# One transposing transfer or two for the split normalised row

## The edit

The transfer of `z2_split` becomes two, each of 128 rows by 512 f16 numbers: the leading part waits for ScalarE's semaphore (`hi_done`) and for the free buffer, the remainder behind it in the queue waits for VectorE's semaphore (`lo_done`). Both count on the same landing semaphore, so the two waits on it count 32 for each tile where they counted 16.

```diff
             def transpose_z2(n):
-                sp.wait_ge(lo_done, n + 1)
-                sp.wait_ge(scores_done, n - 1)
-                sp.dma_start_transpose(z2T[:, n % 2, :, :],
-                                       z2_split[:, n % 2, :, :].rearrange("p h d -> p (h d)")).then_inc(z2_landed[n % 2], 16)
+                for h, split_done in enumerate((hi_done, lo_done)):
+                    sp.wait_ge(split_done, n + 1)
+                    if h == 0:
+                        sp.wait_ge(scores_done, n - 1)
+                    sp.dma_start_transpose(z2T[:, n % 2, h * KT:(h + 1) * KT, :],
+                                           z2_split[:, n % 2, h, :]).then_inc(z2_landed[n % 2], 16)
...
                 if n - 2 >= PE_Z2:
-                    act.wait_ge(z2_landed[par], 16 * ((n - PE_Z2) // 2))
+                    act.wait_ge(z2_landed[par], 32 * ((n - PE_Z2) // 2))
...
                 else:
-                    pe.wait_ge(z2_landed[j % 2], 16 * ((n - PE_Z2) // 2 + 1))
+                    pe.wait_ge(z2_landed[j % 2], 32 * ((n - PE_Z2) // 2 + 1))
```

## The program it belongs to

```python
# x, ctx: (4, 512, 512); gate_w: (1251, 512); gate_b: (1251,); vector_pool: (1250, 33, 512)
def layernorm(x): return (x - mean(x)) / sqrt(var(x) + 1e-5)

# stage 1: both operands rounded to fp8 e4m3 with one scale each, multiplied per batch
x = x + (fp8(layernorm(x)) @ fp8(ctx) + mask)
# stage 2: each row picks the gate with the highest score and adds that gate's vector
scores = layernorm(x) @ gate_w.T + gate_b            # (4, 512, 1251)
idx = argmax(scores, -1)
x = x + where(idx == 1250, layernorm(x), vector_pool[min(idx, 1249), 16])
```

## Where the time went without the edit

| | |
|---|---|
| median of 3 runs (lowest, highest) | 193.42 us (191.45, 193.84) |
| the profiled execution's own time | 193.04 us |
| its span in the profile | 191.2 us |
| TensorE matmul, busy | 136.2 us, 71% of the span |
| VectorE, busy | 146.3 us, 77% |
| GpSimd, busy | 119.6 us, 63% |
| ScalarE, busy | 90.4 us, 47% |
| TensorE waiting for `z2T` transfers | 3.6 us in 3 waits, the longest 2.0 us |
| `z2T` transfers, from issue to landing | 3.0 us least, 3.3 us median, 4.4 us most |

### Its profile

How to read it: one execution, slowest core, us unless ns; L and a number is a source line. 1 busy time by engine, 2 the same in 40 slices (tenths; PEclk the granted TensorE clock), 3 DMA queues, 4 the chain that set the end, 5 groups by cost and what they waited for, 6 DMA issues and landing times.

```text
span 191.2 us, 2269 instructions
## 1 busy us (share of the span) xinstructions
PE 136.2 (71%) x741; PEld 74.8 (39%) x741; DVE 146.3 (77%) x236; ACT 90.4 (47%) x124; POOL 119.6 (63%) x137
## 2 busy tenths in 40 slices
PE   0000042775687895999799899995999999999900
PEld 0000031653434343354454445543455455455500
DVE  1779899999784984699699699699876786783541
ACT  2079862999558315853655457258034214210000
POOL 3487770716987365459959969987987246244440
PEclk9999999999999699699999999999999999999995
DMA  6999999399931104203742748239536561563133
GB/s 215 330 391 387 387 386 346 85 146 197 206 69 24 31 0 110 47 11 82 191 111 68 164 101 202 74 98 135 154 82 156 147 168 44 121 165 111 37 135 106
DMA packets 32522, 28.78 MB, mean 150 GB/s; under 512 B 22171, under 2 KB 22427, under 8 KB 32510
## 3 DMA queue, kind: packets, MB, share of 16 engines
q1 hardware_dynamic: 29646, 21.30, 38.4%
q0 software_dynamic: 2864, 7.34, 17.3%
HBM read 19.19 MB, written 4.19 MB: 122 GB/s over the span
## 4 chain that ended last, share of the span: by engine, by line
PE 28%; DVE 21%; POOL 16%; ACT 12%; DMA 10%; issue 9%; SPq 2%; POOLq 0%; DVEq 0%; ACTq 0%
PE scores L992 8%; PE scores L993 8%; PE scores L994 8%; POOL qx L400 5%; DMA x_sb<-in_x 5%; DVE idx L940 4%; DVE sums L934 4%; PE prod L972 3%; DVE cmax L777 2%; DMA z2T<-gate_sb 2%; ACT qw L598 2%; POOL small L455 2%; POOL z L506 2%; ACT qw L591 2%; DVE mv_stats L739 2%
## 5 line engine op out<-in xcount | busy, mean ns | idle before, releaser
L992 PE MATMUL scores<-whi,z2T 128*128 128x512 f16 (+1 forms) x192 | 66.6, 347 | 4.8 <-DMA z2T<-gate_sb 3.6
L993 PE MATMUL scores<-wlo,z2T 128*128 128x512 f16 (+1 forms) x192 | 66.4, 346 | 0.0
L994 PE MATMUL scores<-whi,z2T 128*128 128x512 f16 (+1 forms) x192 | 66.1, 344 | 0.0
L568 ACT ACTIVATE trans<-x_sb,small 128x512 f32<-128x512 f32 x13 | 10.2, 782 | 48.5 <-POOL small L455 46.5
L506 POOL DMA_INDIRECT z<-in_L_ffn_vector_pool,pool_row x16 | 20.0, 1247 | 17.9 <-DVE pool_row L942 16.4
L992 PEld LDWEIGHTS scores<-whi,z2T 128*128 128x128 f16 x192 | 18.9, 98 | 24.4 <-DMA z2T<-gate_sb 5.4
L1002 PE MATMUL scores<-ident,gate_sb 128*128 128x128 f32 (+1 forms) x40 | 7.4, 347 | 28.3 <-DMA gate_sb<-in_L_ffn_gate_w 26.5
L934 DVE CUSTOM_DVE_ANT_0 sums<-scores,gb 128x1251 f32<-128x1251 f32 x15 | 21.8, 1454 | 5.3 <-PE scores L994 5.3
L993 PEld LDWEIGHTS scores<-wlo,z2T 128*128 128x128 f16 x192 | 19.0, 99 | 16.6 <-issue 1.1
L994 PEld LDWEIGHTS scores<-whi,z2T 128*128 128x128 f16 x192 | 18.9, 98 | 16.1 <-issue 1.4
L940 DVE FIND_INDEX8 idx<-top,sums 128x8 uint32<-128x1251 f32 x16 | 23.3, 1455 | 0.0
(11 more groups left out here) (100 smaller groups left out, 213.6 us busy)
## 6 DMA issues: line engine op xcount, KB each, us to landing
ctx_sb<-in_ctx SPq DMA_DIRECT2D x4, 1024.0 KB, 14.9
out<-x_sb SPq DMA_DIRECT2D x15, 256.0 KB, 2.3
x_sb<-in_mask_Bx1xS_ff POOLq DMA_DIRECT2D x3, 1024.0 KB, 14.6
x_sb<-in_x SPq DMA_DIRECT2D x4, 512.0 KB, 5.1
x_sb<-in_x SPq DMA_DIRECT2D x2, 1024.0 KB, 10.2
gate_sb<-in_L_ffn_gate_w SPq DMA_DIRECT2D x2, 1024.0 KB, 14.5
gb<-in_L_ffn_gate_b SPq DMA_DIRECT2D x1, 625.5 KB, 11.9
mask_sb<-in_mask_Bx1xS_ff SPq DMA_DIRECT2D x1, 256.0 KB, 11.5
```

Source lines behind the costliest of these rows:

```text
L992: pe.matmul(dst, z2lo[:, par, k, :], whi[:, k, lo:hi], start=k == 0, stop=False)
L993: pe.matmul(dst, z2hi[:, par, k, :], wlo[:, k, lo:hi], start=False, stop=False)
L994: last = pe.matmul(dst, z2hi[:, par, k, :], whi[:, k, lo:hi], start=False, stop=k == KT - 1)
```

## A guess before measuring

From about 133 us TensorE was taken to bound the kernel, released by tile 9's z2T transfer. Removing nothing there and adding 0.5 to 1.2 us to 193.4 us gave about 194.3 us, range 192.8 to 196.4 us.

## Timing with the edit

Change in run time: +2.7%.

The changed kernel takes 198.64 us, median of 4 runs (197.07 to 200.13), against 193.63 us (191.45 to 194.5) before: a ratio of 1.0269 with a 95% interval of 1.0138 to 1.04. It is slower, by about 5.0 us; whether by more than 2% the interval leaves open. Ratios and intervals leave out runs that are more than 1.5% above the fastest of the same kernel, medians do not. The profiled execution took 199.91 us, its span is 198.1 us.

A forecast was written before the change was run, and what follows sets the result against it.

The forecast's parts named there:

- The early start is worth nothing, as the queue reaches the transfer long after both halves are done: At tile 9's z2T transfer, the removable 0.69 us wait saves nothing: remainder finished at 125.04 us, SyncE's queue arrived at 128.86.
- A half holds the queue as long as the whole, 1.25 us: In SyncE's queue, each half-size transpose takes 1.25 us, two 2.50 us, against 1.27 us for one whole z2T transfer.
- The second half lands 2.5 us after its issue, so the pair about 0.5 us later than the whole: For z2T landings, two halves take 1.25 + 2.5 = 3.75 us, against 3.3 us for one whole.
- Only tile 9's landing counts in full, since the steps of VectorE and GpSimd leave TensorE slack at the earlier tiles: Tile 9's transfer releases TensorE's scores near 133 us; earlier late landings stall TensorE about a microsecond or less, with some slack.
- the sum: Whole kernel: 193.4 us plus 0.5 to 1.2 us from tile 9's later landing, about 194.3 us.
- Slower, if the five tiles behind fp8 transposes each lose a full issue, 199.5 us: Tiles 4, 6, 7, 9 and 11 lose 5 x 1.25 = 6 us, none absorbed; chance of slower by over 2%: 0.11.

## Review

### Why the prediction was wrong

The kernel became about 5.0 us slower (193.63 to 198.64 us, ratio 1.0269). The forecast was a loss of 0.9 us, no change by the 2% bound. The main cause: at tiles 4, 7 and 11 the transfer of the remainder, issued 1.25 us behind that of the leading part, lands 3.8 to 3.9 us after its issue instead of 2.5, because its completion falls among or right behind the packets of GpSimd's gather. TensorE therefore waits 8.0 us for z2T instead of 3.6 in the profiled executions. With the gather's bytes cut to a thirty-second, the median landing (of the even tiles) fell from 3.5 to 2.4 us and the cost of two transfers from 5.0 to 2.0 us.

Point by point:

- *The early start is worth nothing, as the queue reaches the transfer long after both halves are done.* Right, as far as the noise lets one see. With the early start undone and two transfers kept, the kernel took 199.24 us (ratio 1.0291, 1.0189 to 1.0394), not to be told from the changed kernel, and TensorE waited no longer for z2T, 6.8 us in total.
- *A half holds the queue as long as the whole, 1.25 us.* Right: 1.26 us for each half against 1.27 for the whole at tile 4.
- *The second half lands 2.5 us after its issue, so the pair about 0.5 us later than the whole.* This is the step that failed. The 2.5 us was the median of the fp8 transposes, most of whose completions meet no gather. At tile 4 the pair landed 5.17 us after its first issue against 3.09 us for the whole, 2.1 us later. What was left out is what else the DMA engines move when the second half lands. The trace before showed it twice: the gather issued at 92.32 us had its first packets at 94.5 us, just behind the landing at 94.14, and two fp8 transposes of half the size that did meet a gather, issued at 71.58 and 72.81 us, landed after 3.7 and 3.4 us.
- *Only tile 9's landing counts in full, since the steps of VectorE and GpSimd leave TensorE slack at the earlier tiles.* This failed too. At tile 4 the slack was half a microsecond (scores done at 100.57 us, VectorE's next step on them at 101.09); after, VectorE waited 4.32 us there. With two transfers at tile 4 alone the kernel took 195.72 us against 193.69 (ratio 1.0115, 1.0066 to 1.0164), 2.0 us from a place that was put down as absorbed. Tile 9, which was to carry the sum, was sized about right: the last recorded count of its pair came 4.83 us after the first issue, 0.4 us more than the 4.39 us before, where 0.6 was forecast. But it made TensorE wait 1.95 us before and not at all after, as TensorE, held up at the earlier tiles, was still busy when it landed, at 137.96 us.
- *The clock* was in no term. Tile 4's wait of 4.21 us let TensorE's clock fall, and its scores took 9.0 us at a mean of 0.70 instead of 6.4 at 1.00. With unused matmuls in that gap the scores took 6.4 us, and the kernel 197.29 us, still 1.0204 times the time before (1.0127 to 1.028): the fall is a consequence and at most a smaller part. At tile 4 the clock fell with waits of 2.91, 2.96 and 4.21 us and stayed with 1.53 and 2.43. The Trainium skill ("TensorE: Matmul & The Clock Gate", part 1) has two clock levels, 1.2 and 2.4 GHz, and the lower one for an idle engine. The waits at tile 4 agree with it. The length of a wait alone does not settle it, though: with one transfer put back at five tiles, the clock fell after a wait of 2.22 us at tile 9.
- *Slower, if the five tiles behind fp8 transposes each lose a full issue, 199.5 us* (193.4 + 5 x 1.25 is 199.65). This, the way held for unlikely, had the place right: with one transfer put back at tiles 4, 6, 7, 9 and 11, and two at the other eight, the kernel took 193.65 us (ratio 1.0005, 0.9958 to 1.0052). It was not five equal losses: TensorE waited at tiles 4, 7 and 11 alone, for 4.21, 1.90 and 1.85 us.

How the rest of the cost, the 2.0 us that two transfers take with a small gather, divides between the longer issue and other traffic was not tried, so its cause stays open.

### What to carry to other kernels

A transfer split in two is two issues and two completions: before splitting, find the wait that ends last at each tile, because an early start can help only where the queue is idle when the first part is ready. A landing time read from another transfer of the same size holds only with the same neighbours on the DMA engines, so look at what is issued in the microseconds around the new landing, above all a transfer that the old one just missed. And treat slack as a number at each place: half a microsecond does not take up two, and a wait of two to four microseconds on TensorE can be followed by slow matmuls.

### What the runs showed of the hardware that was not expected

- A completion can come late after the data has gone: at tile 4 the 512 data packets of the second half were moved by about 95.5 us and it landed at 97.37 us, with a gather of 64 packets of 4 KB between, the longest of 1.06 us. In the kernel before, where the gather's packets began 0.8 us behind the last completion write, the whole transfer landed after 3.09 us.
- The transfer that looked slow in the kernel before, tile 9's with 4.39 us, stands beside a single 16 KB packet of the instruction queue, started at 128.85 us and 1.43 us long; completion packets near it took up to 1.63 us instead of 0.01. With the gather's bytes cut to a thirty-second and one transfer, tile 9's still took 4.82 us, again with such a packet on its way, so it is not the gather's bytes that make it late. That the 16 KB packet does was not tested.
